# A four-direction selective scan whose halves run in another order, with one PSUM sum for neighbours on the same half of y

### Which function is being tuned?

```python
x0 = xc.reshape(b, DI, L)
x1 = jnp.transpose(xc, (0, 1, 3, 2)).reshape(b, DI, L)
xs = jnp.stack([x0, x1, x0[:, :, ::-1], x1[:, :, ::-1]], axis=1)
...
    def step(h, inp):
        u_t, d_t, B_t, C_t = inp
        h = jnp.exp(d_t[..., None] * A) * h + (d_t * u_t)[..., None] * B_t[:, :, None, :]
        return (h, jnp.einsum('bkdn,bkn->bkd', h, C_t))
...
ys = ssm_scan(xs, delta, A, Bs, Cs) + Ds[None, :, :, None] * xs
y0 = ys[:, 0] + ys[:, 2, :, ::-1]
y1 = ys[:, 1] + ys[:, 3, :, ::-1]
y1 = jnp.transpose(y1.reshape(b, DI, w, h), (0, 1, 3, 2)).reshape(b, DI, L)
y = jnp.transpose((y0 + y1).reshape(b, DI, h, w), (0, 2, 3, 1))
y = layer_norm(y, ong, onb) * z
```

### What does the change do?

The eight halves are taken in the order of a table: direction 0 first and second half, direction 2, then direction 1 and direction 3. Where a half covers the same half of y as the one before it (the third and the seventh), its products are added to the sum that is already open: it is not opened anew, y is not reloaded into it, and the half before is not stored. The counts that the waits compare are changed to six stores a layer. The store of the second half of direction 2 now stands ahead of direction 1.

```diff
+ORDER = ((0, 0), (0, 1), (2, 1), (2, 0), (1, 0), (1, 1), (3, 1), (3, 0))
+OPENS = (0, 1, 3, 4, 5, 7)
+SUMS = len(OPENS)
...
         def stage(kh):
-            k = kh // NH
-            j = kh % NH if k < 2 else NH - 1 - kh % NH
+            k, j = ORDER[kh]
             return k, j, k % 2 == 1, k >= 2
+
+        def opens(kh):
+
+            return kh in OPENS
+
+        def closes(kh):
+
+            return kh + 1 == KH or kh + 1 in OPENS
+
+        def closed(kh):
+
+            return sum(1 for h in range(kh) if closes(h))
...
                         if follows:
-                            accumulate(gb - 1, 3, stop=first)
+                            accumulate(gb - 1, 3, stop=first and opens(kh))
...
-                        if first:
-                            pe.wait_ge(y_evac, ONE + it * (KH * DT) + kh * DT)
-                        accumulate(gb, 0, start=first)
+                        if first and opens(kh):
+                            pe.wait_ge(y_evac, ONE + it * (SUMS * DT) + closed(kh) * DT)
+                        accumulate(gb, 0, start=first and opens(kh))
...
-                        if not last:
+                        if not last and opens(kh):
...
-                            if s == 7 and first and kh > 0:
+                            if s == 7 and first and kh > 0 and opens(kh):
                                 store_y(kh - 1)
```

More of the change, by code:

```diff
@@ L234, in _ @@
                     sp.dma_start(win[:, :], w_in[bass.ds(l, 1)].rearrange("l p w -> (l p) w")).then_inc(win_loaded, 16)
-                    sp.wait_ge(y_evac, ONE + it * (KH * DT))
+                    sp.wait_ge(y_evac, ONE + it * (SUMS * DT))
                     sp.sem_inc(space_seen, 1)
@@ L269, in _ @@
                                 sp.dma_start(crep[:, m, :], row(N + i * BODY + m)).then_inc(c_copied[m], 16)
-                sp.wait_ge(y_evac, ONE + (b + 1) * (depth * KH * DT))
+                sp.wait_ge(y_evac, ONE + (b + 1) * (depth * SUMS * DT))
                 sp.dma_start(wtail[:, 0:W_TAIL], w_tail).then_inc(tail_loaded, 16)
@@ L440, in _ @@
                     norm_sums(e + 1, y, DT, 128, mean384,
-                              lambda j: pe.wait_ge(y_evac, ONE + (it + 1) * (KH * DT)))
+                              lambda j: pe.wait_ge(y_evac, ONE + (it + 1) * (SUMS * DT)))
                     pe.wait_ge(wout_loaded, 16 * it + 16)
```

### What did one profiled run look like?

How to read it: one execution, slowest core, us unless ns; L and a number is a source line. 1 busy time by engine, 2 the same in 40 slices (tenths; PEclk the granted TensorE clock), 3 DMA queues, 4 the chain that set the end, 5 groups by cost and what they waited for, 6 DMA issues and landing times.

```text
span 28393.0 us, 377928 instructions
## 1 busy us (share of the span) xinstructions
PE 24024.8 (85%) x77112; PEld 11738.0 (41%) x77112; DVE 22724.8 (80%) x19296; ACT 20405.6 (72%) x36044; POOL 20230.3 (71%) x10948
## 2 busy tenths in 40 slices
PE   8888888888888888888888888888888888888888
PEld 4444444444444444444444444444434444444443
DVE  8877777777887777877788777777778877777777
ACT  7777777777777777777677777777767777777776
POOL 7766677667777667766777767776777777667667
PEclk9999999999999999999999999999999999999999
DMA  2222222222222222222222222222222222222222
GB/s 80 70 69 69 69 69 69 69 69 65 80 70 69 69 69 69 70 69 68 65 80 70 69 69 69 70 69 69 69 66 79 70 69 69 69 69 69 69 68 64
DMA packets 1021174, 1983.04 MB, mean 70 GB/s; under 512 B 114832, under 2 KB 114960, under 8 KB 1014032
## 3 DMA queue, kind: packets, MB, share of 16 engines
q1 hardware_dynamic: 1019408, 1962.36, 22.2%
HBM read 1939.88 MB, written 22.02 MB: 69 GB/s over the span
## 4 chain that ended last, share of the span: by engine, by line
issue 24%; PE 23%; DVE 19%; POOL 19%; ACT 11%; POOLq 1%; DMA 1%; DVEq 1%; ACTq 0%; SPq 0%
POOL hb L1041 14%; PE ps L389 10%; DVE hb L864 10%; PE ps L305 7%; DVE y L810 4%; DVE hb L844 3%; ACT scaled L639 2%; ACT ps L668 2%; PE ps L382 2%; POOL work L1007 2%; ACT a_side L668 2%; POOL u_w L997 2%; ACT y L617 2%; PE ps L295 1%; PE ps L337 1%
## 5 line engine op out<-in xcount | busy, mean ns | idle before, releaser
L1041 POOL TENSOR_TENSOR hb<-hb,crep 128x1536 f32<-128x1536 f32 x4608 | 15883.4, 3454 | 1124.1 <-DVE hb L864 921.4
L389 PE MATMUL ps<-hb,cst 128*128 128x512 f32 x27648 | 13655.3, 632 | 2426.5 <-POOL hb L1041 1838.4
L389 PEld LDWEIGHTS ps<-hb,cst 128*128 128x128 f32 x27648 | 5129.9, 199 | 7978.7 <-issue 5513.6
L668 ACT ACTIVATE ps<-work,a_neg 128x512 f32<-128x512 f32 x6912 | 4710.7, 682 | 3156.1 <-DVE hb L864 2926.3
L639 ACT ACTIVATE scaled<-xnr,bt 128x384 f32<-128x384 f32 x9216 | 5437.4, 602 | 0.0
L864 DVE TENSOR_TENSOR_SCAN hb<-a_side,ps 128x512 f32<-128x512 f32 x3456 | 4013.5, 1203 | 1302.0 <-PE ps L382 1278.6
L1037 POOL COPY carry<-hb 128x3 f32 x2304 | 437.8, 190 | 6469.8 <-DVE hb L864 6469.8
L864 DVE TENSOR_TENSOR_SCAN hb<-a_side,carry,ps 128x512 f32<-128x512 f32 x3456 | 4215.9, 1261 | 787.1 <-PE ps L382 770.8
L668 ACT ACTIVATE a_side<-work,a_neg 128x512 f32<-128x512 f32 x6912 | 4746.2, 709 | 0.0
L382 PE MATMUL ps<-cst,scaled 128*128 128x128 f32 x27648 | 3966.1, 282 | 787.0 <-DVE hb L864 754.6
L382 PEld LDWEIGHTS ps<-cst,scaled 128*128 128x128 f32 x27648 | 3234.8, 144 | 2669.4 <-issue 1193.8
(11 more groups left out here) (120 smaller groups left out, 18931.0 us busy)
## 6 DMA issues: line engine op xcount, KB each, us to landing
crep<-rows_bc SPq DMA_DIRECT2D x4608, 256.0 KB, 3.1
brep<-rows_bc SPq DMA_DIRECT2D x2304, 256.0 KB, 3.2
wout<-w_out SPq DMA_DIRECT2D x36, 1641.0 KB, 7.0
wscan<-w_scan SPq DMA_DIRECT2D x36, 870.0 KB, 4.5
win<-w_in SPq DMA_DIRECT2D x36, 785.0 KB, 4.6
rows_bc<-xd SPq DMA_DIRECT2D x144, 128.0 KB, 2.0
x<-x_in SPq DMA_DIRECT2D x4, 768.0 KB, 5.7
out<-x SPq DMA_DIRECT2D x4, 768.0 KB, 4.3
```

Source lines behind the costliest of these rows:

```text
L389: mm = pe.matmul(ps[:, Y0 + d, :], ident, hb[:, m, d, :], start=start, stop=stop)
L668: nc.scalar.activation(to, delta(kh)[:, s % DT, :], ACT.Exp, scale=a_neg[:, bass.ds(k * N * DT + i * STEPS + s, 1)]).then_inc(exp_done, 1)
L1041: pool.tensor_tensor(hb[:, nn, :, :], hb[:, nn, :, :], spread_c(crep, nn), ALU.mult)\
```

### How long did it take before?

| what | value |
|---|---|
| median of 3 runs | 28389.23 us (28361.56 to 28426.15) |
| the profiled execution's own time | 28394.81 us |
| its span in the profile | 28393.0 us |
| mean granted TensorE clock | 0.941 |
| busy: TensorE matmuls, VectorE, ScalarE, GpSimd | 24024.8, 22724.8, 20405.6, 20230.3 us |
| GpSimd's product with C (L1041) | 4608 times, 15883.4 us, mean 3454 ns; idle before it 1124.1 us |
| TensorE's sums (L389) | 27648 matmuls, 13655.3 us, mean 632 ns |
| VectorE's scans (L864) | 13824 in four groups, means 1202 to 1262 ns |
| ScalarE's stores of y (L617) | 864, shortest 570, median 804, longest 1095 ns |
| TensorE's reloads of y (L424) | 1728, 1253.3 us, median 805 ns |

### What was expected?

GpSimd was taken to set the pace in first halves, VectorE and TensorE having slack. The fifth half's 1.91 us a layer times 36 layers, about 69 us, off 28389 us gave 28320 us, range 28250 to 28390 us.

### What happened to the run time?

The edit hardly moved the run time (+0.27%).

The changed kernel takes 28479.21 us (median of 9 runs, 28457.31 to 28517.18) against 28402.48 us for the kernel before (9 runs): a ratio of 1.0027, with a 95% interval of 1.0019 to 1.0036. It is slower by about 77 us.

What follows compares the result with a forecast made beforehand.

Steps and rivals of the forecast that it cites:

- The step that failed first: Whole kernel: only the fifth half's 1.91 us a layer, times 36 layers, was taken off 28389 us, about 69 us.
- Its first step: Fifth half: a row-wise store replaces the column store ahead of it, removing GpSimd idle of 0.43 + 1.48 = 1.91 us a layer.
- Its second: Second halves of the directions: they trade one column store for one row store among themselves, so their sum stays.
- The price that it read for a reload: Removed reloads: three matmuls a half, about 0.6 us each by rows and 1.0 us by columns, ending in a TensorE wait.
- The step that failed inside the scan: Third and seventh halves: removing their row-wise stores gives next to nothing; the reloads end in a TensorE wait for GpSimd anyway.
- The doubt that the prediction named: Next boundary: GpSimd's 1.91 us is taken back waiting for VectorE and turned tiles, time stays about 28390 us; within 0.2%: 0.37.
- A chance of 6% for slower: Whole kernel: chance 0.06 that the change makes it slower, beside 0.57 for faster by over 0.2% and 0.37 within 0.2%.

### Why was the prediction wrong?

The forecast was 28320 us, 69 us less; the kernel takes 28479 us, 77 us more than before.

**The main cause is TensorE's clock between the scans, where nothing was changed.** The step that failed first is that the forecast added up savings inside the scan and put the rest of a layer at no change, without a reason. Within an image the stretch between two scans grew from 165.98 to 169.21 us a layer, 103 us over the 32 of them. Of these 3.23 us, 2.85 us lie in three projections whose instructions are the same: up and down together took 42.99 us on average and not 41.47 us, the next layer's input projection 23.68 us and not 22.35 us. In the fourth layer the up and down projections, the same 96 matmul records, took 43.20 us at a granted clock of 0.96 and not 41.50 us at 1.00, and the input projection of the next layer 24.20 us at 0.86 and not 22.10 us at 1.00. Ahead of each, TensorE waits for a norm. Ahead of the up-projection this wait is as long in both kernels (2.00 or 2.01 us in all 32 stretches), yet after it the clock is at its lower level (1.2 GHz) in 23 stretches of the changed kernel and in none of the kernel before. So not the wait's length but where it lies against the steps of the clock (the moments at which it changes level) decides here, and the change moved that. Measured from the end of the scan, the first fall of the clock in the stretch comes at 10.36 us or later in all 32 stretches of the kernel before, and none has the lower level early in the up-projection. In the changed kernel it comes at 10.00 to 10.29 us in 23 stretches, which all have it there and last 170.2 us on average, and at 10.30 us or later in the other nine, which don't have it and last 166.6 us.

Two interventions show it. With matmuls on constants put into TensorE's waits of this stretch, the clock stayed at 1.00 in these projections of both kernels; the stretches took 163.47 us in the kernel before and 163.41 us in the changed one, and the times were 28348.96 and 28328.62 us: the loss is gone, and both beat the kernel before (28412.14 us in those runs). And a ScalarE copy of 0.31 us a layer, put into the kernel before at the end of its scan, brought the pattern of the changed kernel: 23 of 32 stretches with the lower clock early in the up-projection, a stretch of 168.68 us, 28463.52 us in all, for 11 us of added work. There the first fall of the clock in the slow stretches is where it was before, 10.39 to 10.47 us after the end of the scan; it is the work that moved, by 0.19 us at the last store. So the line at 10.3 us holds for the first two kernels alone. Measured from the end of the last store it holds for all five kernels without the added matmuls: the first fall comes at 1.11 us or earlier in every stretch with the lower clock early in the up-projection, and at 1.12 us or later in every other.

The Trainium skill has the ground of it in "TensorE: Matmul & The Clock Gate", part 1 on the clock gate: the lower clock is the default, activity lifts it, and the watch over that runs freely, so that the moment of a change depends on where the work falls. The runs here agree: a copy of 0.31 us a layer brought the lower clock into 23 of 32 up-projections. The same page of the Trainium skill puts the penalty of the ramp to the full clock at under 1% of a typical kernel's span and advises against fitting a count of slow matmuls. That is said of the ramp as a kernel starts; here the trace of the kernel before has 536 separate stretches at the lower clock, and that of the changed kernel 709. The 103 us are 0.4% of this kernel, but they decided on which side of zero the change came out.

**The prediction's sum held in the terms that it priced and failed in those that it put at nothing.** Its first step, that the fifth half gains 1.91 us a layer because its store is now row-wise, held on average: that half went from 80.3 to 78.5 us on GpSimd, 1.8 us. In the layer that the 1.91 us were read from it didn't hold: GpSimd's two waits were 0.43 and 1.48 us and became 1.28 and 1.49 us, behind sums at the lower clock. Its second, that the fourth and the sixth half trade a store without a net effect, held too: 153.4 us before, 153.3 us after. The price that it read for a reload, 0.6 us by rows and 1.0 us by columns, is that of one record, and a matmul here is two: the pair took 1.02 and 1.88 us in the fourth layer. Its sum put the reloads at nothing and didn't use that price, but it understates how much of TensorE's waits they filled.

**The step that failed inside the scan is that taking away stores and reloads in the third and the seventh half changes next to nothing, since TensorE waits for GpSimd there anyway.** These halves became longer, 77.9 to 78.9 us and 78.9 to 80.3 us. The reloads had filled TensorE's waits; without them 10.2 and 12.5 us of these halves, counted on VectorE, ran at the lower clock (4.0 and 6.0 us before), and the slower sums made VectorE and GpSimd wait in later bodies. Three matmuls with weights of zero in place of the reloads brought the halves to 77.1 and 78.6 us, with 3.4 and 6.3 us at the lower clock. So 1.9 us of gain and 2.4 us of loss stand against each other, the first, second and eighth halves together gained 1.2 us, and the scan ended 0.75 us shorter, 27 us in all.

**The doubt that the prediction named, that the gain is taken back at the next boundary, was the wrong one:** it was outweighed in a part of the layer the prediction did not look at. A chance of 6% for slower was too low for a kernel whose granted clock of 0.941 already said that TensorE was often at its lower level.

The new order alone, with eight stores and reloads, takes 28550.85 us, 0.51% more than the kernel before. There the stretch between the scans is 166.63 us, as before, and the loss is in the scan: 617.71 us, most of it in the eighth half, 74.6 us and not 71.0 us, with the same instructions and 10.2 us at the lower clock and not 2.6 us. So no fixed cost of the order can be told from these runs, nor a saving of the merged sums: the kernel with them is some 72 us faster than this one, but the eighth half alone makes 145 us of difference between the two. Why the eighth half and the end of the scan fall where they do against the clock's steps stays open.

### What carries over to other kernels?

Where TensorE's granted clock is under 1, a change is not summed up from the waits it removes alone: look at TensorE's waits also in stages that the change does not touch (here those of 2.0 to 2.7 us ahead of projections and sums), since moving them by tenths of a microsecond (0.19 us with the copy) can add or take a stretch at half the rate. Work that sits in such a wait may be holding the clock up, and taking it away can cost more than it saves. Compare two kernels once more with TensorE kept busy in the waits of the stages that the change doesn't touch: what is left of the difference then no longer holds the clock's part in those stages, though it still holds that in the stages left as they were (here the scan).

### What did the runs show of the hardware that was not expected?

24 matmuls a layer whose results nobody reads made the kernel before 63 us faster (28348.96 us against 28412.14 us). Three matmuls with weights of zero made a half of the scan 1.9 us shorter (77.80 to 75.90 us in the fourth layer). The same instructions of the eighth half took 71.40 us at a granted clock of 1.00 in one kernel and 76.10 us at 0.93 in another. In the kernel before alone they took 69.9 us on GpSimd in 27 layers and 74.4 us in nine. And the stretches between two scans form two groups in the five kernels without added matmuls, 164.7 to 167.0 us and 167.9 to 174.2 us, according to whether the first fall of the clock comes at 1.12 us after the end of the last store or later, or at 1.11 us or earlier.
